# Three Sobel sums and four pair sums on GpSimd, the reciprocal root in accumulator banks, in a fused mixer and diffusion kernel

## Chip, cores and metric

The kernel runs on one core of one Trainium2 chip. The metric is the device time of one launch in microseconds (us). Three runs of the kernel before gave 24445.91, 24455.0 and 24457.65 us, so the median is 24455.0 us.

## What is computed

Two layers stand one after the other, each added to its input. Layer 0 is a state space mixer over tokens. The change does not touch it. Layer 1 is a diffusion layer over an image batch of 4 x 128 x 128 pixels with 256 channels. Cut to what matters:

```
gy, gx = _sobel(h)
Dx = 1.0 / (gy * gy / LAM2 + 1.0)
Dy = 1.0 / (gx * gx / LAM2 + 1.0)
...
Bx, By = (Dx * DT, Dy * DT)
E = (ux + vy) * DT
D = 1.0 / (1.0 + 2.0 * Bx + 2.0 * By)
cm_x, cp_x = (-Ax + 2.0 * Bx, Ax + 2.0 * Bx)
cm_y, cp_y = (-Ay + 2.0 * By, Ay + 2.0 * By)
for _ in range(K):          # K = 5
    prev = h
    h = D * (c0 * h0 - 2.0 * E * h + cm_x * jnp.roll(h, 1, axis=2) + cp_x * jnp.roll(h, -1, axis=2)
             + cm_y * jnp.roll(h, 1, axis=3) + cp_y * jnp.roll(h, -1, axis=3))
    h = h + D * (2.0 * DT) * fsrc
    h0 = prev
return relu(bn(h))
```

`Ax` and `Ay` come from two 3x3 depthwise convolutions, a batch norm and a relu. `_sobel` is the sum over rows and columns with weights 1, 2, 1 of a difference, on a padded image.

## The kernel before

The channels lie on the 128 partitions, in two halves (index k). Channels p of both halves are neighbours, so a roll over channels by one is partly an exchange of the halves and partly a shift over partitions. The image is cut into 128 units: 4 images times 32 strips of 4 rows. One unit is 2 x 4 x 128 = 1024 float32 values for each partition. Every engine runs its own hand-written list, `prep(0)`, then `period(u)` for each of the 128 units, then `finish`. Engines meet only at semaphores. There is no scheduler: the order in each `period` is the order on the engine.

In period u, the five time steps of unit u run, and the coefficients of unit u+1 are made between them. Four engines share a time step:

- VectorE (DVE) multiplies the state with the coefficients: `near_products` (line 1587, 2048 values: the parts OWN and SAME of `q_mid`), `far_products` (L1594, the part MOVED), `side_pair` (L1601 to L1606, `q_right` and `q_left`), and in steps 1 to 3 `old_product` (L1615). `add_up` then adds the OWN part (L1623) and the side part (L1627) to the new state, which lies in accumulator banks (`state_ps`).
- TensorE (PE) adds the channel terms into the same banks with four matmuls for each step (`channel_terms`): SAME crosswise (L1722, L1723), MOVED shifted over partitions (L1725, L1726). Between the steps it does the convolutions of the next unit, nine taps at a time (L1750), the exchange `swirl` and `shift`, and the transposes of the finished unit (L1777).
- GpSimd (POOL) subtracts the two side products (`merge_sides`, L1524), adds the source in steps 2 to 4 (`add_source`, L1519), and makes coefficients. `rows(u+2)` (L1466, L1468, L1471) makes the row sums and row differences from which the Sobel terms come; `add_residual` (L1529) closes unit u-1.
- ScalarE (ACT) seeds two state banks (`seed`, L1345), normalizes the input (`norm`, L1319), squares the Sobel terms (`squares`, L1349, L1351, and L1354 which starts the denominator), and takes the reciprocal root by Ln (L1359) and Exp (L1361), each behind a table load.

Made for unit u+1 in period u, on VectorE: `sobel` (L1640, L1645, L1646) stands in step 0 between the side pair and `add_up`. `denominator` (L1652) stands behind `add_up` of step 0. `diffusivities` (L1657, L1659, L1661, L1662, L1664) stands in step 1 between `old_product` and `add_up`. The tiles `den`, `rec`, `sqy` and `sqx` of these lie in SBUF. `work_a` and `work_b` are accumulator banks of the two convolutions.

`add_up` of step it waits for `acc_mm` (the four matmuls), from step 2 on for `own_sourced` (GpSimd added the source to OWN), and for `sides_merged`.

Of the kernel before, what the change touches and what calls it, by code (L numbers as in the profile page):

```python
# [11 lines left out]
P = 128  # L12
# [1041 lines left out]
def diffusion_layer(nc, a, ctx, ident, minus_half, x1_mv, B, H, W, C):  # L1054
# [117 lines left out]
    sqy = sb("sqy", [P, KC, ROWS, W])  # L1172
    sqx = sb("sqx", [P, KC, ROWS, W])
# [27 lines left out]
    LAST = K_STEPS - 1  # L1201

# [26 lines left out]
    seeded = signal("seeded", 2)  # L1229
    acc_mm = signal("acc_mm", K_STEPS)  # L1230
# [81 lines left out]
    def _(act):  # L1312
# [34 lines left out]
        def squares(u):  # L1347
            wait(act, sobel_done, u, 2)
            nc.scalar.activation(flat(sqy[:]), flat(sqy[:]), ACT.Square, scale=0.5).then_inc(squared.sem, 1)  # L1349
            wait(act, sobel_done, u, 3)  # L1350
            nc.scalar.activation(flat(sqx[:]), flat(sqx[:]), ACT.Square, scale=0.5).then_inc(squared.sem, 1)  # L1351
            wait(act, squared, u, 2)
            wait(act, dd_done, u - 1, 4)
            nc.scalar.activation(flat(den[:]), flat(sqx[:]), ACT.Copy, bias=1.0 + 2 * DT).then_inc(den_x.sem, 1)  # L1354

        def first_reciprocal(u):
# [4 lines left out]
            nc.scalar.activation(flat(rec[:]), flat(rec[:]), ACT.Exp, bias=root_bias[:], scale=-1.0  # L1361
                                 ).then_inc(rec_done.sem, 1)
# [95 lines left out]
    def _(pool):  # L1458
# [14 lines left out]

        def channel_product(u):
# [6 lines left out]
        def channel_sums(u, par):  # L1481

            same = c_mid[:, par, SAME]
            wait(pool, chan_done, u, 1)
            tt(same[:, 1], chan[:, 0], sqy[:, 0], ALU.subtract).then_inc(chan_done.sem, 1)
            tt(same[:, 0], chan[:, 1], sqy[:, 1], ALU.add).then_inc(chan_done.sem, 1)
            wait(pool, chan_done, u, 3)
            tt(chan[:, 1], chan[:, 1], sqy[:, 1], ALU.subtract).then_inc(chan_done.sem, 1)
            tt(chan[:, 0], chan[:, 0], sqy[:, 0], ALU.add).then_inc(chan_done.sem, 1)

        def side_factors(u, par):
# [28 lines left out]

        def merge_sides(u, it):
# [9 lines left out]
        def prep(u, par):  # L1531
            rows(u, par)
            channel_product(u)
# [4 lines left out]
            rows(u + 1, 1 - par)  # L1538

# [29 lines left out]
    def _(dve):  # L1569
# [47 lines left out]
        def add_up(u, it):  # L1617
# [15 lines left out]
        def sobel(u):  # L1633

            def shifted(t, j):
                return t[:, :, :, j:j + W].rearrange(cells)

            wait(dve, rows_done, u, 2)
            wait(dve, chan_done, u - 1, 5)
            stt(sqy[:].rearrange(cells), shifted(row_dif, 1), 2.0, shifted(row_dif, 0), ALU.mult, ALU.add  # L1640
                ).then_inc(sobel_done.sem, 1)
# [222 lines left out]
```

## Time and profile before

| | |
|---|---|
| median of three runs | 24455.0 us |
| profiled execution, its own time | 24447.79 us |
| span of the profiled execution | 24446.0 us |
| granted TensorE clock, mean | 0.971 |
| layer 1 (from the first near product of unit 0) | from 16140.5 us to the end |
| one period of layer 1 | 64.84 us |

Lines are read so: a start in us from the beginning of the span, a duration in us, the engine, the line of the kernel, what is written and read, and in brackets how long the engine stood idle before the instruction and whose end released it. The start is that at which the engine took the instruction up, so an instruction that is held up inside reads as a long duration.

### The profile page before, as it was taken

How to read it: one execution, taken by the hardware profiler on the slowest of the kernel's cores; microseconds unless marked ns; L12 is line 12 of the kernel's file. 1: busy time of each engine (PE TensorE's matmuls, PEld its weight loads, DVE VectorE, ACT ScalarE, POOL GpSimd, SP SyncE). 2: the span in 40 equal slices, each digit the busy share in tenths (PEclk: the TensorE clock that was granted, in tenths of full speed). 3: DMA queues.
4: the chain of work that ended last, by engine and by line, in shares of the span. 5: the costliest groups of instructions: out<-in, count | busy, mean ns of one | idle time of the engine just before them, and what ended most of it. 6: DMA issues, size and time to landing. Idle time of an engine off the chain costs nothing. (4 is left out here: it accounts for less than half of the span.)

```text
span 24446.0 us, 200601 instructions
## 1 busy us (share of the span) xinstructions
PE 21464.0 (88%) x56604; PEld 9732.6 (40%) x56604; DVE 22686.3 (93%) x19425; ACT 13728.1 (56%) x26642; POOL 19885.0 (81%) x10627
## 2 busy tenths in 40 slices
PE   3888888888888888888888888888889898888988
PEld 1444444444444444444444444433333333333333
DVE  7999999999999999999999999979999999999999
ACT  2666666666666666666666666633433334343343
POOL 3888888888888888888888888867777777777776
PEclk9999999999999999999999999999999999999999
DMA  3222222222222222222222222210000000000000
GB/s 148 83 82 82 82 82 82 83 82 82 82 82 82 84 82 82 81 82 82 82 82 83 83 81 82 83 38 27 27 30 27 30 27 30 27 27 30 27 30 24
DMA packets 474969, 1597.12 MB, mean 65 GB/s; under 512 B 37904, under 2 KB 237968, under 8 KB 338688
## 3 DMA queue, kind: packets, MB, share of 16 engines
q1 hardware_dynamic: 473856, 1584.29, 18.3%
q8 instruction: 453, 7.42, 0.1%
q14 instruction: 660, 5.41, 0.1%
HBM read 1445.74 MB, written 138.41 MB: 65 GB/s over the span
## 5 line engine op out<-in xcount | busy, mean ns | idle before, releaser
L532 POOL TENSOR_TENSOR hc<-hh,c_wide 128x1024 f32<-128x1024 f32 x4096 | 9625.9, 2358 | 1516.3 <-DVE hh L789 1500.2
L789 DVE TENSOR_TENSOR_SCAN hh<-dA_ps,hh 128x1024 f32<-128x1024 f32 x4096 | 9348.1, 2282 | 338.2 <-ACT dA_ps L584 338.2
L877 PE MATMUL y_ps<-hc,ident 128*128 128x512 f32 x13312 | 6427.0, 607 | 0.1
L584 ACT ACTIVATE dA_ps<-delta,decay 128x511 f32<-128x511 f32 x8192 | 5316.5, 681 | 1842.8 <-DVE hh L789 1827.0
L780 DVE TENSOR_TENSOR hh<-du,B_ps 128x1022 f32<-128x1022 f32 x4096 | 4923.0, 1202 | 689.8 <-PE B_ps L864 592.1
L877 PEld LDWEIGHTS y_ps<-hc,ident 128*128 128x128 f32 x13312 | 2589.7, 195 | 2411.6 <-issue 2261.2
L864 PE MATMUL B_ps<-bc,select 96*128 96x512 bf16 x4096 | 1619.4, 395 | 651.3 <-DVE hh L780 643.8
L1519 POOL TENSOR_TENSOR q_mid<-q_mid,src 128x1024 f32<-128x1024 f32 x384 | 907.8, 2364 | 1385.9 <-DVE q_mid L1587 1385.9
L910 PE MATMUL G<-xi,conv_of 128*128 128x512 f32 x4096 | 1947.9, 597 | 99.1 <-ACT z L691 69.2
L1750 PE MATMUL work_a<-sn,taps 128*128 128x508 f32 (+2 forms) x4608 | 2008.6, 588 | 15.7
L1750 PE MATMUL work_b<-sn,taps 128*128 128x508 f32 (+2 forms) x4608 | 2002.4, 587 | 3.4 <-ACT sn L1319 3.4
L538 POOL TENSOR_TENSOR hc<-hc 128x1024 f32<-128x1024 f32 x768 | 1810.7, 2358 | 60.2
L1524 POOL TENSOR_TENSOR q_right<-q_right,q_left 128x1024 f32<-128x1024 f32 x512 | 1320.4, 2579 | 488.4 <-DVE q_left L1606 488.4
L1722 PE MATMUL state_ps<-q_mid,ident 128*128 128x512 f32 x1280 | 770.7, 688 | 875.3 <-DVE q_mid L1587 868.8
L1587 DVE TENSOR_TENSOR q_mid<-c_mid,state_ps 128x2048 f32<-128x2048 f32 x640 | 1462.0, 2284 | 30.8 <-DVE state_ps L1631 0.5
L1750 PEld LDWEIGHTS work_a<-sn,taps 128*128 128x128 f32 x4608 | 858.5, 188 | 1144.1 <-issue 1131.4
L1750 PEld LDWEIGHTS work_b<-sn,taps 128*128 128x128 f32 x4608 | 869.2, 189 | 1095.0 <-issue 1078.7
L898 PE MATMUL G<-xnT,in_w 128*128 128x512 f32 x2048 | 1095.9, 661 | 195.9 <-ACT xnT L607 152.9
L864 PEld LDWEIGHTS B_ps<-bc,select 96*128 96x128 bf16 x4096 | 401.7, 98 | 2073.7 <-DVE hh L780 1524.9
L910 PEld LDWEIGHTS G<-xi,conv_of 128*128 128x128 f32 x4096 | 755.3, 189 | 1043.0 <-issue 969.1
L1386 ACT ACTIVATE ax<-work_a,bn_b,bn_s 128x512 f32<-128x512 f32 x256 | 197.0, 769 | 1646.9 <-PE work_a L1750 1646.9
L961 PE MATMUL G<-out_w,xs 128*128 128x256 f32 x4096 | 1065.5, 383 | 59.2 <-ACT z L691 58.0
(200 smaller groups left out, 35151.2 us busy)
## 6 DMA issues: line engine op xcount, KB each, us to landing
c_wide<-c_dram SPq DMA_DIRECT2D x1024, 1024.0 KB, 4.6
xh<-x_dram SPq DMA_DIRECT2D x240, 384.0 KB, 4.7
stat_x<-in_x SPq DMA_DIRECT2D x32, 2048.0 KB, 8.3
xt<-in_x SPq DMA_DIRECT2D x128, 512.0 KB, 5.8
xr<-in_x SPq DMA_DIRECT2D x128, 512.0 KB, 5.8
x_dram<-x SPq DMA_DIRECT2D x128, 512.0 KB, 6.7
xres<-x_dram SPq DMA_DIRECT2D x128, 512.0 KB, 5.6
out<-ot SPq DMA_DIRECT2D x128, 512.0 KB, 3.2
```

The lines of the kernel that those rows point to most:

```text
L532: tt(hc[:, v % HC], hh[:, v % HH], c_wide[:, v // CG % 2, v % CG].unsqueeze(1).broadcast_to([P, MH, T]), ALU.mult).then_inc(hC_done.sem, 1)
L538: tt(hc[:, v % HC], hc[:, v % HC], hc[:, (v - 1) % HC], ALU.add).then_inc(pair_summed.sem, 1)
L584: last = nc.scalar.activation(dA_ps[:, v % 2, k, 1:T], delta[:, t % 2, m, 1:T], ACT.Exp, scale=decay[:, m, n:n + 1])
L780: tt(hh[:, v % HH, :, 1:T], du[:, t % 2, half, 1:T], B_ps[:, 1:T].unsqueeze(1).broadcast_to([P, MH, T - 1]), ALU.mult).then_inc(dBu_done.s ...
L789: nc.vector.tensor_tensor_scan(states, dA_ps[:, v % 2].rearrange("p k t -> p (k t)"), states, 0.0, ALU.mult, ALU.add).then_inc(scan_done.s ...
L864: nc.tensor.matmul(B_ps[:], select[:, n, :], bc3[:, t % 2], start=True, stop=True).then_inc(B_ready.sem, 1)
L877: last = nc.tensor.matmul(y_ps[:, k], ident[:], hc[:, v % HC, k], start=(n == 0), stop=(n == N - 1))
L898: last = nc.tensor.matmul(G[:], in_w[:, k, m * P:(m + 1) * P], xnT[:, t % 3, k], start=(k == 0), stop=(k == KC - 1))
L910: last = nc.tensor.matmul(G[:], conv_of[:, m, tap, :], xi[:, m, tap:tap + T], start=(tap == 0), stop=(tap == TAPS - 1))
L1524: tt(flat(q_right[:]), flat(q_right[:]), flat(q_left[:]), ALU.subtract).then_inc(sides_merged.sem, 1)
L1587: tt(q_mid[:, 0:2].rearrange("p c k r w -> p c (k r w)"), c_mid[:, par, 0:2].rearrange("p c k r w -> p c (k r w)"), twice(h), ALU.mult).th ...
L1750: mm = nc.tensor.matmul(out[:, k, r0:r1, w0:w1], taps[:, conv, k, 3 * i + j, :], sn[:, par, k, r0 + i:r1 + i, w0 + j:w1 + j], start=(n == ...
```

## The change

Three things are changed, all in layer 1.

1. VectorE's three Sobel instructions are gone. GpSimd has three in their place: `sobel(u+2)` makes `dif_two`, the sum of neighbouring columns of `row_dif`, and `sobel_ends(u+2)` makes `sqy` as the sum of neighbouring columns of `dif_two`, and `sqx` as a difference of `row_sum`. They run one unit further ahead, so `sqy` and `sqx` now have two buffers each. On ScalarE `squares(u+1)` moves to the front, between `seed(u, 0)` and `norm(u+2)`. On VectorE `denominator(u+1)` moves to the place of the Sobel instructions, ahead of `add_up(u, 0)`.
2. The reciprocal root goes to `work_b`, accumulator banks, instead of `rec` in SBUF: ScalarE's Exp writes it there, and four of VectorE's five `diffusivities` instructions read or write it there. The Exp has to wait until `flux_c` has read the convolution in `work_b`, so `flux_c` moves between Ln and Exp.
3. In steps 0 and 1 the SAME part is added to OWN crosswise by GpSimd (`merge_same`, two instructions of 512 values a step) instead of by two matmuls on TensorE. `add_up` of these steps waits for it.

```
+        def first_exponential(u):
+            wait(act, den_log, u, 1)
+            wait(act, ay_done, u, 1)
+            nc.scalar.activation(flat(work_b[:]), flat(rec[:]), ACT.Exp, bias=root_bias[:], scale=-1.0
                                  ).then_inc(rec_done.sem, 1)
...
@@ scalar period @@
             seed(u, 0)
+            if prepares:
+                squares(u + 1, 1 - par)
             if ahead:
                 norm(u + 2, par)
             seed(u, 1)
             if prepares:
-                squares(u + 1)
-                first_reciprocal(u + 1)
+                first_logarithm(u + 1)
                 flux_c(u + 1)
+                first_exponential(u + 1)
...
@@ gpsimd @@
+        def sobel(u, par):
+            wait(pool, rows_done, u, 3)
+            tt(dif_two[:, :, :, 0:W + 1].rearrange(cells), row_dif[:, :, :, 0:W + 1].rearrange(cells),
+               row_dif[:, :, :, 1:W + 2].rearrange(cells), ALU.add).then_inc(sobel_done.sem, 1)
+        def sobel_ends(u, par):
...
+            tt(sqy[:, par].rearrange(cells), dif_two[:, :, :, 0:W].rearrange(cells),
+               dif_two[:, :, :, 1:W + 1].rearrange(cells), ALU.add).then_inc(sobel_done.sem, 1)
+            tt(sqx[:, par].rearrange(cells), row_sum[:, :, :, 2:W + 2].rearrange(cells),
+               row_sum[:, :, :, 0:W].rearrange(cells), ALU.subtract).then_inc(sobel_done.sem, 1)
...
+        def merge_same(u, it):
+            wait(pool, near_done, u, it + 1)
+            own, same = q_mid[:, OWN], q_mid[:, SAME]
+            tt(own[:, 0], own[:, 0], same[:, 1], ALU.add).then_inc(same_merged.sem, 1)
+            tt(own[:, 1], own[:, 1], same[:, 0], ALU.subtract).then_inc(same_merged.sem, 1)
...
@@ vector @@
+            if it < SAME_STEPS:
+                wait(dve, same_merged, u, 2 * it + 2)
             tt(new, new, flat(q_mid[:, OWN]), ALU.add).then_inc(sums.sem, 1)
...
             wait(dve, rec_done, u, 1)
-            stt(flat(den[:]), flat(den[:]), -4 * DT * DT, flat(rec[:]), ALU.add, ALU.mult).then_inc(coef.sem, 1)
+            stt(flat(den[:]), flat(den[:]), -4 * DT * DT, flat(work_b[:]), ALU.add, ALU.mult).then_inc(coef.sem, 1)
...
             if prepares:
-                sobel(u + 1)
+                denominator(u + 1, 1 - par)
             add_up(u, 0)
-            if prepares:
-                denominator(u + 1)
...
@@ tensor @@
+            if it >= SAME_STEPS:
+                wait(pe, near_done, u, it + 1)
```

On VectorE, step 0 of a period in the middle of layer 1, before; `den<-sqy,den` is the denominator:

```order
L1587 TENSOR_TENSOR q_mid<-c_mid,state_ps 128x2048
L1594 TENSOR_TENSOR q_mid<-c_mid,state_ps 128x1024
L1601 TENSOR_TENSOR q_right<-c_right,state_ps 128x8x127
L1603 TENSOR_TENSOR q_right<-c_right,state_ps 128x8
L1604 TENSOR_TENSOR q_left<-c_left,state_ps 128x8x127
L1606 TENSOR_TENSOR q_left<-c_left,state_ps 128x8
L1640 SCALAR_TENSOR_TENSOR sqy<-row_dif 128x1024
L1645 TENSOR_TENSOR sqy<-sqy,row_dif 128x1024
L1646 TENSOR_TENSOR sqx<-row_sum 128x1024
L1623 TENSOR_TENSOR state_ps<-state_ps,q_mid 128x1024
L1627 TENSOR_TENSOR state_ps<-state_ps,q_right 128x1024
L1652 SCALAR_TENSOR_TENSOR den<-sqy,den 128x1024
```

The same place in the changed kernel:

```order
L1633 TENSOR_TENSOR q_mid<-c_mid,state_ps 128x2048
L1640 TENSOR_TENSOR q_mid<-c_mid,state_ps 128x1024
L1647 TENSOR_TENSOR q_right<-c_right,state_ps 128x8x127
L1649 TENSOR_TENSOR q_right<-c_right,state_ps 128x8
L1650 TENSOR_TENSOR q_left<-c_left,state_ps 128x8x127
L1652 TENSOR_TENSOR q_left<-c_left,state_ps 128x8
L1684 SCALAR_TENSOR_TENSOR den<-sqy,den 128x1024
L1671 TENSOR_TENSOR state_ps<-state_ps,q_mid 128x1024
L1675 TENSOR_TENSOR state_ps<-state_ps,q_right 128x1024
```

Three instructions are gone, and the denominator now stands ahead of the two additions.

On GpSimd, from the side merge of step 0 to the source addition of step 2, before:

```order
L1524 TENSOR_TENSOR q_right<-q_right,q_left 128x1024
L1466 TENSOR_TENSOR row_two<-sn 128x1300
L1468 TENSOR_TENSOR row_dif<-sn 128x1040
L1471 TENSOR_TENSOR row_sum<-row_two 128x1040
L1524 TENSOR_TENSOR q_right<-q_right,q_left 128x1024
L1519 TENSOR_TENSOR q_mid<-q_mid,src 128x1024
```

The same stretch in the changed kernel, from the first `merge_same`; `q_mid<-q_mid` of 512 values is `merge_same`, and behind the last row the source addition of step 2 follows:

```order
L1555 TENSOR_TENSOR q_mid<-q_mid 128x512
L1556 TENSOR_TENSOR q_mid<-q_mid 128x512
L1561 TENSOR_TENSOR q_right<-q_right,q_left 128x1024
L1477 TENSOR_TENSOR row_two<-sn 128x1300
L1479 TENSOR_TENSOR row_dif<-sn 128x1040
L1482 TENSOR_TENSOR row_sum<-row_two 128x1040
L1489 TENSOR_TENSOR dif_two<-row_dif 128x8x129
L1555 TENSOR_TENSOR q_mid<-q_mid 128x512
L1556 TENSOR_TENSOR q_mid<-q_mid 128x512
L1561 TENSOR_TENSOR q_right<-q_right,q_left 128x1024
L1499 TENSOR_TENSOR sqy<-dif_two 128x1024
L1501 TENSOR_TENSOR sqx<-row_sum 128x1024
```

Seven instructions have come in: two ahead of each of the two side merges, `dif_two` behind the row sums, and two behind the second side merge.

## Rows read from the trace of the kernel before

**Rows 1.** The page: busy time of each engine, share of the span, instructions.

```profile
PE 21464.0 (88%) x56604; PEld 9732.6 (40%) x56604; DVE 22686.3 (93%) x19425; ACT 13728.1 (56%) x26642; POOL 19885.0 (81%) x10627
```

**Rows 2.** Instruction groups by line from 16200 us: count, busy us, mean ns, idle before.

```profile
L1645 DVE TENSOR_TENSOR sqy<-sqy,row_dif 128x1024 f32<-128x1024 f32 x126 | 397.3, 3153 | 17.1 <-DVE sqy L1640 0.5
```

**Rows 3.** Timeline of VectorE, step 0 of one period: start, duration, engine, line.

```profile
20036.78 2.29 DVE L1587 TENSOR_TENSOR q_mid<-c_mid,state_ps 128x2048 f32<-128x2048 f32 x1
...
20042.51 1.22 DVE L1640 SCALAR_TENSOR_TENSOR sqy<-row_dif 128x1024 f32<-128x1024 f32 x1
20043.86 3.15 DVE L1645 TENSOR_TENSOR sqy<-sqy,row_dif 128x1024 f32<-128x1024 f32 x1
...
20050.47 1.40 DVE L1652 SCALAR_TENSOR_TENSOR den<-sqy,den 128x1024 f32<-128x1024 f32 x1
20051.79 2.27 DVE L1587 TENSOR_TENSOR q_mid<-c_mid,state_ps 128x2048 f32<-128x2048 f32 x1
```

**Rows 4.** Timeline of VectorE, step 1 and the end of the same period.

```profile
20058.83 2.27 DVE L1657 SCALAR_TENSOR_TENSOR den<-den,rec 128x1024 f32<-128x1024 f32 x1
20061.14 1.22 DVE L1659 SCALAR_TENSOR_TENSOR rec<-den,rec 128x1024 f32<-128x1024 f32 x1
...
20064.79 1.23 DVE L1664 TENSOR_TENSOR den<-sqx,sqy 128x1024 f32<-128x1024 f32 x1
...
20068.46 2.29 DVE L1587 TENSOR_TENSOR q_mid<-c_mid,state_ps 128x2048 f32<-128x2048 f32 x1
...
20097.72 1.23 DVE L1623 TENSOR_TENSOR state_ps<-state_ps,q_mid 128x1024 f32<-128x1024 f32 x1 [0.82 <-PE state_ps L1726]
...
20101.62 2.29 DVE L1587 TENSOR_TENSOR q_mid<-c_mid,state_ps 128x2048 f32<-128x2048 f32 x1
```

**Rows 5.** Timeline of GpSimd in the same period.

```profile
20038.21 2.38 POOL L1529 TENSOR_TENSOR fo<-fo,xres 128x1024 f32<-128x1024 f32 x1 [1.60 <-ACT fo L1409]
20042.68 3.25 POOL L1524 TENSOR_TENSOR q_right<-q_right,q_left 128x1024 f32<-128x1024 f32 x1 [2.09 <-DVE q_left L1606]
20048.29 2.49 POOL L1466 TENSOR_TENSOR row_two<-sn 128x1300 f32<-128x1300 f32 x1 [2.36 <-DVE sqx L1646]
20050.74 3.38 POOL L1468 TENSOR_TENSOR row_dif<-sn 128x1040 f32<-128x1040 f32 x1
20054.08 2.02 POOL L1471 TENSOR_TENSOR row_sum<-row_two 128x1040 f32<-128x1040 f32 x1
...
20070.82 2.36 POOL L1519 TENSOR_TENSOR q_mid<-q_mid,src 128x1024 f32<-128x1024 f32 x1 [10.80 <-DVE q_mid L1587]
...
20077.76 1.29 POOL L1485 TENSOR_TENSOR c_mid<-chan,sqy 128x512 f32<-128x512 f32 x1
...
20087.44 2.19 POOL L1495 TENSOR_TENSOR c_right<-dd,ax 128x1024 f32<-128x1024 f32 x1
```

**Rows 6.** Timeline of GpSimd ahead of the first period, VectorE idle.

```profile
16084.21 2.38 POOL L1468 TENSOR_TENSOR row_dif<-sn 128x1040 f32<-128x1040 f32 x1
```

**Rows 7.** Timeline of ScalarE in the period of rows 3.

```profile
20038.22 1.02 ACT L1345 COPY state_ps<-src 128x1024 f32<-128x1024 f32 x1
...
20049.27 1.06 ACT L1354 ACTIVATE den<-sqx 128x1024 f32<-128x1024 f32 x1
...
20054.36 1.15 ACT L1361 ACTIVATE rec<-rec,root_bias 128x1024 f32<-128x1024 f32 x1
20055.42 1.43 ACT L1397 ACTIVATE ay<-work_b,bn_b,bn_s 128x512 f32<-128x512 f32 x2
20056.74 1.12 ACT L1417 COPY ot<-work_a 128x512 f32<-128x512 f32 x2
```

**Rows 8.** Timeline of TensorE in the same period.

```profile
20043.80 7.85 PE L1750 MATMUL work_b<-sn,taps 128*128 128x512 f32 x18
...
20070.89 1.76 PE L1722 MATMUL state_ps<-q_mid,ident 128*128 128x512 f32 x2 [4.96 <-DVE q_mid L1587]
```

**Rows 9.** Timeline of TensorE in an earlier period with a shorter pause.

```profile
18108.56 2.04 PE L1722 MATMUL state_ps<-q_mid,ident 128*128 128x512 f32 x2 [2.96 <-DVE q_mid L1587]
```

More of the change, by code:

```diff
@@ L1171, in diffusion_layer @@
     row_dif = sb("row_dif", [P, KC, ROWS, W + 2])
-    sqy = sb("sqy", [P, KC, ROWS, W])
-    sqx = sb("sqx", [P, KC, ROWS, W])
+    dif_two = sb("dif_two", [P, KC, ROWS, W + 2])
+    sqy = sb("sqy", [P, 2, KC, ROWS, W])
+    sqx = sb("sqx", [P, 2, KC, ROWS, W])
     den = sb("den", [P, KC, ROWS, W])
@@ L1201, in diffusion_layer @@
     LAST = K_STEPS - 1
+    SAME_STEPS = 2
     xh_loaded = signal("xh_loaded", 32)
@@ L1532, in prep @@
             rows(u, par)
+            sobel(u, par)
+            sobel_ends(u, par)
             channel_product(u)
@@ L1538, in prep @@
             rows(u + 1, 1 - par)
+            sobel(u + 1, 1 - par)
+            sobel_ends(u + 1, 1 - par)
         def finish(u):
@@ L1546, in period @@
                 add_residual(u - 1)
+            merge_same(u, 0)
             merge_sides(u, 0)
@@ L1549, in period @@
                 rows(u + 2, par)
+                sobel(u + 2, par)
+            merge_same(u, 1)
             merge_sides(u, 1)
+            if ahead:
+                sobel_ends(u + 2, par)
             add_source(u, par, 2)
@@ L1631, in add_up @@
                 tt(new, new, flat(q_left[:]), ALU.subtract).then_inc(h_done.sem, 1)
[L1633 to L1641, printed above, removed]
-            wait(dve, rows_done, u, 3)
-            wait(dve, side_done, u - 1, 3)
-            wait(dve, sobel_done, u, 1)
-            tt(sqy[:].rearrange(cells), sqy[:].rearrange(cells), shifted(row_dif, 2), ALU.add).then_inc(sobel_done.sem, 1)
-            tt(sqx[:].rearrange(cells), shifted(row_sum, 2), shifted(row_sum, 0), ALU.subtract
-               ).then_inc(sobel_done.sem, 1)
@@ L1649, in denominator, with diffusivities @@
-        def denominator(u):
+        def denominator(u, par):
             wait(dve, den_x, u, 1)
-            stt(flat(den[:]), flat(sqy[:]), 1.0 + 2 * DT, flat(den[:]), ALU.add, ALU.mult).then_inc(coef.sem, 1)
-        def diffusivities(u):
+            stt(flat(den[:]), flat(sqy[:, par]), 1.0 + 2 * DT, flat(den[:]), ALU.add, ALU.mult).then_inc(coef.sem, 1)
+        def diffusivities(u, par):
+            qy, qx = flat(sqy[:, par]), flat(sqx[:, par])
             wait(dve, rec_done, u, 1)
-            stt(flat(den[:]), flat(den[:]), -4 * DT * DT, flat(rec[:]), ALU.add, ALU.mult).then_inc(coef.sem, 1)
+            stt(flat(den[:]), flat(den[:]), -4 * DT * DT, flat(work_b[:]), ALU.add, ALU.mult).then_inc(coef.sem, 1)
@@ L1658, in diffusivities @@
             wait(dve, coef, u, 2)
-            stt(flat(rec[:]), flat(den[:]), 2 * ROOT, flat(rec[:]), ALU.subtract, ALU.mult).then_inc(coef.sem, 1)
+            stt(flat(work_b[:]), flat(den[:]), 2 * ROOT, flat(work_b[:]), ALU.subtract, ALU.mult).then_inc(coef.sem, 1)
             wait(dve, coef, u, 3)
-            stt(flat(sqx[:]), flat(sqx[:]), 1.0, flat(rec[:]), ALU.add, ALU.mult).then_inc(coef.sem, 1)
-            stt(flat(sqy[:]), flat(sqy[:]), 1.0, flat(rec[:]), ALU.add, ALU.mult).then_inc(coef.sem, 1)
+            stt(qx, qx, 1.0, flat(work_b[:]), ALU.add, ALU.mult).then_inc(coef.sem, 1)
@@ L1663, in diffusivities @@
+            stt(qy, qy, 1.0, flat(work_b[:]), ALU.add, ALU.mult).then_inc(coef.sem, 1)
             wait(dve, coef, u, 5)
-            tt(flat(den[:]), flat(sqx[:]), flat(sqy[:]), ALU.add).then_inc(coef.sem, 1)
+            tt(flat(den[:]), qx, qy, ALU.add).then_inc(coef.sem, 1)
         def own_factor(u, par):
@@ L1672, in prep @@
         def prep(u, par):
-            sobel(u)
-            denominator(u)
-            diffusivities(u)
+            denominator(u, par)
+            diffusivities(u, par)
             own_factor(u, par)
```

45 lines of the change are left out of this document (26 added, 19 removed).

## Prediction

> **What bounds the kernel now.** I read the page first: VectorE is busy 93% of the span, TensorE 88%, GpSimd 81% [rows 1]. Layer 0 is not touched, so only layer 1 counts. Its groups show about 126 equal repeats of one period [rows 2], so the timeline of a single period stands for all. From one first near product (20036.78) to the next (20101.62) it takes 64.84 us: step 0 lasts 15.01 us (to 20051.79), step 1 lasts 16.67 us (to 20068.46), steps 2 to 4 together 33.16 us [rows 3, 4]. 128 such periods follow one another through VectorE.
>
> In steps 0 and 1 VectorE hardly stands idle: its own list bounds them, the Sobel instructions and `diffusivities` with it. In steps 2 to 4 it is GpSimd that sets the pace from 20070.82 on, with TensorE 0.82 us behind it at the end [rows 4, 5]. Just before that, GpSimd is idle for 10.80 us [rows 5]. That is the room into which the change moves work.
>
> A second thing is to be seen in the long durations. The addition L1645 takes 3.15 us (3.153 on average over 126) where its neighbour takes 1.22 [rows 2, 3]. It was taken up at 20043.86 while GpSimd's side merge ran to 20045.93, and it ended 1.08 us after that. The merge itself took 3.25 where a GpSimd instruction of its size takes 2.36 (L1519): L1640 had begun first, ended at 20043.73, and the merge ended 2.20 us later [rows 3, 5]. In the same way L1657 takes 2.27 us against 1.22 of its neighbour, and `row_dif` 3.38 us behind the denominator, against 2.38 when VectorE was idle [rows 4 to 6]. So a VectorE instruction with both inputs in SBUF and a GpSimd instruction exclude each other, and the one that is held needs its usual time less about 0.13 us once the other ends. VectorE instructions that read a bank and SBUF, such as the near product at 2.29 and 2.27 us, do not react to GpSimd.
>
> The Trainium skill says the same as a rule ("SBUF — State Buffer", section "Who interferes with whom"): VectorE with two SBUF inputs and a GpSimd instruction that reads SBUF share an exclusive port. The trace agrees, 3.15 us against 1.22.
>
> **Step 0, worked out.** Times are from the first near product.
> - VectorE: the Sobel instructions, which began at 5.73 (20042.51), are gone. The denominator takes their place. Its input is ready: on ScalarE the seed starts at 1.44, and three squares of 1.06 us behind it end near 5.6 [rows 7]. The Sobel terms for them were made a period earlier.
> - GpSimd: `add_residual` runs to 3.81 as before [rows 5]. Then the two halves of `merge_same`, 1.29 us each with an overlap of 0.05 (priced by L1485, of the same size), run to 6.29. The denominator is held by them until 6.29 and ends at 7.37. The side merge is held by it in turn and ends 2.20 later, at 9.57.
> - VectorE's first addition is hidden behind that merge. The second starts 0.12 after it (time from GpSimd to VectorE) and takes 1.26 to the next near product: 10.95.
>
> TensorE is not late here: it has two matmuls fewer, and its four before took only 3.4 us. Step 0 falls from 15.01 to 10.95, a gain of **4.06 us**. All of it is now set by the GpSimd chain residual, same, side.
>
> **Step 1, worked out.** VectorE reaches `diffusivities` 7.04 after the near product as before (20051.79 to 20058.83), at 17.99. Is the reciprocal root there? The convolution starts 1.7 earlier than at 20043.80 and ends near 13.2, then come `flux_c` and Exp (together 3.5 at most of their own time, or 2.4 where they overlap) and a table load (an estimate of 1.4: from 20050.33 to 20054.36 stand two loads and one Ln of 1.15) [rows 7, 8]. That is 17.0 to 18.1, so it just fits; if late, 0.1 us. The first of the five now reads a bank and takes 1.26, not 2.31: that is 1.05 saved. The fifth (`den` from `sqx` and `sqy`) still has both inputs in SBUF. It is taken up 1.26 + 3.65 later, at 22.90 [rows 4].
>
> Meanwhile GpSimd runs without a pause from 9.52: `row_two` 2.45, `row_dif` 2.34, `row_sum` 1.98 plus 0.14 for its own new wait, `dif_two`, two halves 2.48, side merge 2.35. No Sobel instruction of GpSimd is in the trace. The nearest row is L1495, of eight rows of 128 with one padded input: 2.19 us. The bounds are 2.02 (`row_sum`) and 3.0, which is 2.38 with some more for the uneven rows [rows 5, 6]. With 2.19 the side merge ends at 23.40. The fifth instruction is held 0.5 us until then and ends at 24.48, and the next near product starts 2.44 later, at 26.92. Step 1 is 15.97 instead of 16.67: **0.70 us**.
>
> **Steps 2 to 4.** GpSimd must be free when the near product of step 2 ends, at 29.2. The two `sobel_ends` start behind the held fifth instruction: 24.48 + 2.06 + 2.14 = 28.7. So 0.5 us of the 10.80 are left and nothing moves. TensorE's pause ahead of that near product shrinks. Its convolution waits for the copy `ot` (1.12) behind Exp, to 18.1, and ends near 25.9: a pause of 3.3 instead of 4.96. After 4.96 the pair of matmuls takes 1.76 instead of about 1.0 us, at the lower clock [rows 8]. After a pause of 2.96 it was 2.04 [rows 9], and it was slow behind all five pauses of about 3 us that I found. So I take the clock to fall as before, and the 33.16 us stay. The matmuls removed in steps 0 and 1 (3.4 us) lie beside VectorE and give nothing of their own.
>
> **The sum.** 4.06 + 0.70 = 4.76 us a period, 127 times (the last unit prepares nothing) = 605 us. The preparation ahead of the first period gets about 7 us longer, with six Sobel instructions on GpSimd. 24447.8 - 605 + 7 = 23850. The median of the runs lies 7 above the profiled execution: **23857 us**.
>
> A rule speaks against the change. The Trainium skill ("GPSIMD Engine Reference", section "Engine selection") says to keep elementwise work on VectorE, GpSimd being about 2 times slower. The trace agrees on the price, 2.36 against 1.22 us. If the end hung on summed engine time, GpSimd's 11.5 more against VectorE's 6.6 less would be a loss, but the idle 10.80 decides.
>
> **Rivals.**
> - *The clock holds.* The pause of 3.3 us may end before it costs anything. Then TensorE no longer ends step 4 late, and GpSimd does: 0.82 us more a period [rows 4], 5.58 x 127 = 709, so 23753.
> - *Worse meeting on the port, or slower Sobel instructions.* If GpSimd is over 0.5 us earlier, or VectorE as much later, at the fifth instruction, the first `sobel_ends` begins ahead of it and holds it for 1.6 us more: a period of 61.7, so 24056. If the three Sobel instructions take 3.0 us each, 0.8 comes through `dif_two` and about 1.0 through `sobel_ends`, which then overruns the near product: much the same time.
> - *The bank does not free the port* (the change does not do what it says; slower than before). The trace has no instruction of the three-operand kind with a bank as input. If the four that read `work_b` are held by GpSimd all the same, each waits out one GpSimd instruction in a run that has no pause: 4 x 2.2 = 8.8 us, a period of about 68.9 and 24960 us. It decides from three of the four held, since the gain is 4.76. Against it: the near product and L1623 keep 2.29 and 1.23 beside a busy GpSimd.
> - *GpSimd keeps the port between two of its own instructions*, so that the denominator waits for several: 2.3 a piece, slower from three on. Against it: the denominator was taken up at 20050.47 during `row_two` and got the port ahead of `row_dif`, which was next [rows 3, 5].
> - *No change:* some new wait of 4.5 us a period. I see none.
>
> **How the numbers follow.** Forecast as worked out, between 23810 and 23930 by the Sobel price 2.02 to 2.4: 0.60. Clock holds: 0.13. Port or Sobel price: 0.19. Slower, by the two port rivals: 0.05. Within 0.2%: 0.03. The range from 23730 to 24060 takes in the first three. 0.2% (49 us) is about what a measurement of this kernel can tell. Faster 0.92, same 0.03, slower 0.05.
>
> **What would show it.** In the changed trace: near products 0 to 1 some 11.0 apart and 1 to 2 some 16.0, the rest 33.2. The denominator 1.6 us and the side merge behind it 3.2 us long. The `work_b` instructions at 1.22 beside a busy GpSimd, the fifth at 1.7. GpSimd's Sobel instructions at 2.2, and its pause ahead of the source addition of step 2 down to 0.5. The pair of matmuls behind the pause still near 1.8. The fifth instruction over 3 us, or a Sobel instruction over 2.5, would show the second rival. Any `work_b` instruction over 2 us would show the third.

## The result and the profile after

| | median us | lowest to highest |
|---|---|---|
| before, beside it | 24454.4 | 24445.9 to 24457.7 |
| after | 23846.2 | 23838.7 to 23859.1 |

The ratio is 0.9752 (95% interval 0.9735 to 0.9769): 608 us faster. The forecast was a time of 23857 us. The profiled execution took 23838.72 us, its span is 23836.9 us, and the mean granted clock is 0.971, as before.

The page shows how the engine times moved, against [rows 1]. VectorE has 782 us less, GpSimd 1344 us more, and the whole is still shorter.

```profile
PE 21010.7 (88%) x55580; PEld 9522.8 (40%) x55580; DVE 21904.5 (92%) x19041; ACT 13700.0 (57%) x26642; POOL 21228.9 (89%) x11523
```

All step times below are distances between the starts of near products, as means over the 126 periods from the second to the last but one of each kernel's trace.

| us | step 0 | step 1 | steps 2, 3, 4 | period (lowest to highest) |
|---|---|---|---|---|
| before | 15.01 | 16.67 | 10.74, 10.76, 11.67 | 64.84 (64.03 to 65.65) |
| forecast | 10.95 | 15.97 | 33.16 together | 60.08 |
| after | 10.95 | 15.70 | 10.98, 10.63, 11.71 | 59.97 (59.01 to 61.17) |

In the timeline of VectorE the near products (L1633) mark the steps of one period, the first from 20004.71 to 20020.41 being step 1. This part answers to [rows 3, 4].

```profile
20004.71 2.29 DVE L1633 TENSOR_TENSOR q_mid<-c_mid,state_ps 128x2048 f32<-128x2048 f32 x1
...
20011.77 1.21 DVE L1690 SCALAR_TENSOR_TENSOR den<-den,work_b 128x1024 f32<-128x1024 f32 x1
20013.02 1.23 DVE L1692 SCALAR_TENSOR_TENSOR work_b<-den,work_b 128x1024 f32<-128x1024 f32 x1
20014.28 1.22 DVE L1694 SCALAR_TENSOR_TENSOR sqx<-sqx,work_b 128x1024 f32<-128x1024 f32 x1
20015.42 1.21 DVE L1695 SCALAR_TENSOR_TENSOR sqy<-sqy,work_b 128x1024 f32<-128x1024 f32 x1
20016.67 1.30 DVE L1697 TENSOR_TENSOR den<-sqx,sqy 128x1024 f32<-128x1024 f32 x1
...
20020.41 2.29 DVE L1633 TENSOR_TENSOR q_mid<-c_mid,state_ps 128x2048 f32<-128x2048 f32 x1
...
20054.67 2.29 DVE L1633 TENSOR_TENSOR q_mid<-c_mid,state_ps 128x2048 f32<-128x2048 f32 x1
...
20060.40 1.62 DVE L1684 SCALAR_TENSOR_TENSOR den<-sqy,den 128x1024 f32<-128x1024 f32 x1
...
20064.35 1.23 DVE L1675 TENSOR_TENSOR state_ps<-state_ps,q_right 128x1024 f32<-128x1024 f32 x1 [1.18 <-POOL q_right L1561]
20065.62 2.29 DVE L1633 TENSOR_TENSOR q_mid<-c_mid,state_ps 128x2048 f32<-128x2048 f32 x1
```

And GpSimd in the same stretch, which answers to [rows 5]:

```profile
20010.21 1.91 POOL L1489 TENSOR_TENSOR dif_two<-row_dif 128x1032 f32<-128x1032 f32 x1
...
20014.53 2.36 POOL L1561 TENSOR_TENSOR q_right<-q_right,q_left 128x1024 f32<-128x1024 f32 x1
20016.85 2.87 POOL L1499 TENSOR_TENSOR sqy<-dif_two 128x1024 f32<-128x1024 f32 x1
20019.68 1.89 POOL L1501 TENSOR_TENSOR sqx<-row_sum 128x1024 f32<-128x1024 f32 x1
20022.78 2.36 POOL L1549 TENSOR_TENSOR q_mid<-q_mid,src 128x1024 f32<-128x1024 f32 x1 [1.21 <-DVE q_mid L1633]
...
20056.10 2.38 POOL L1566 TENSOR_TENSOR fo<-fo,xres 128x1024 f32<-128x1024 f32 x1 [1.98 <-ACT fo L1417]
20058.42 1.29 POOL L1555 TENSOR_TENSOR q_mid<-q_mid 128x512 f32<-128x512 f32 x1
20059.65 1.29 POOL L1556 TENSOR_TENSOR q_mid<-q_mid 128x512 f32<-128x512 f32 x1
20060.88 3.36 POOL L1561 TENSOR_TENSOR q_right<-q_right,q_left 128x1024 f32<-128x1024 f32 x1
```

In step 0 (from 20054.67) GpSimd runs residual, two halves of SAME, side merge without a gap, and VectorE's second addition waits 1.18 us for the merge. The denominator is held to 1.62 by the halves, and holds the merge to 3.36 in turn. In step 1 the instructions that read `work_b` take 1.21 to 1.23 us although GpSimd is busy beside all of them. The pause of GpSimd ahead of the source addition of step 2 has shrunk from 10.80 to 1.21 us.

TensorE has a pause of about 3.4 us ahead of step 2 in 119 of the periods. Two of the pauses, in its timeline, answering to [rows 8]:

```profile
16487.43 1.10 PE L1753 MATMUL state_ps<-q_mid,ident 128*128 128x512 f32 x2 [3.46 <-DVE q_mid L1633]
16488.36 1.02 PE L1754 MATMUL state_ps<-q_mid,neg_one 128*128 128x512 f32 x2
...
20022.85 2.05 PE L1753 MATMUL state_ps<-q_mid,ident 128*128 128x512 f32 x2 [3.45 <-DVE q_mid L1633]
20024.69 1.91 PE L1754 MATMUL state_ps<-q_mid,neg_one 128*128 128x512 f32 x2
```

The two pauses are equal, and the convolution ahead of each reads the same (18 matmuls in 7.92 us, behind an idle time of 1.25 and 1.24), but the first pair behind them takes 1.10 us in one place and 2.05 in the other. The busy time of the engines in the stretches behind (stretch, its length, then busy us and count of PE, PEld, DVE, ACT and POOL) has the granted clock as the number after POOL's: 1.00 in the first and 0.60 in the last, so a part of the last ran at the lower of the two levels (1.2 GHz). The stretch between them lies behind a third pause, of 3.43 us, where the first pair took 1.10 us and the clock fell all the same (0.79).

```profile
16487.00:16491.00 4.00, 3.57 (x9) 1.69 (x10) 3.97 (x7) 0.64 (x3) 3.64 (x2) 1.00 0.02 4
16367.00:16375.00 8.00, 7.00 (x13) 3.06 (x14) 6.84 (x8) 1.21 (x4) 7.07 (x4) 0.79 0.00 0
20022.00:20030.00 8.00, 7.15 (x10) 3.09 (x11) 6.11 (x8) 1.06 (x3) 7.22 (x4) 0.60 0.01 3
```

Of the 119 pauses of 3.43 to 3.48 us, 85 were followed by a slow first pair (over 1.3 us) and 34 were not. But a first pair of plain length does not mean that the clock held. In 15 of the 34 it fell 0.8 to 1.4 us after the pair had begun, as in the stretch of 0.79. So there are three kinds of periods, by the granted clock behind the pause: 19 without a fall last 59.03 us on average, 65 with a shorter time at the low level last 59.70, and 35 in which it lasts twice as long (as in the stretch of 0.60) last 60.98. This is why the period now scatters over 2.2 us. It was near 64.8 in 106 of 126 periods before.

### The profile page after: what moved, and what is told of

Read it like the earlier page. It is cut to its first block and busy times, and to the rows that moved or that the text cites. A ratio compares the mean times of both kernels' runs of the same rounds, so it can differ in the third digit from the quotient of the medians.

```text
span 23836.9 us, 199450 instructions
## 1 busy us (share of the span) xinstructions
PE 21010.7 (88%) x55580; PEld 9522.8 (40%) x55580; DVE 21904.5 (92%) x19041; ACT 13700.0 (57%) x26642; POOL 21228.9 (89%) x11523
## 5 line engine op out<-in xcount | busy, mean ns | idle before, releaser
L1633 DVE TENSOR_TENSOR q_mid<-c_mid,state_ps 128x2048 f32<-128x2048 f32 x640 | 1463.7, 2287 | 34.8
L1671 DVE TENSOR_TENSOR state_ps<-state_ps,q_mid 128x1024 f32<-128x1024 f32 x640 | 785.2, 1227 | 364.0 <-PE state_ps L1757 342.4
```

The lines of the kernel that those rows point to most:

```text
L1633: tt(q_mid[:, 0:2].rearrange("p c k r w -> p c (k r w)"), c_mid[:, par, 0:2].rearrange("p c k r w -> p c (k r w)"), twice(h), ALU.mult).th ...
```

## The experiments

The theory: step 0 now hangs on the GpSimd chain, step 1 on VectorE's list, whose `work_b` reads the banks have taken off the shared port, and steps 2 to 4 partly on the lower clock behind TensorE's pause. The experiments leave out one part at a time, move one instruction of the chain, fill the pause, and then go on where the chain and the port still cost something.

**The changed kernel once more**, run beside three of the variants below: part 3 left out, the residual moved, the pause filled.

> The changed kernel once more, beside the three variants that are compared with it. Expected: 23846 us give or take 15, and the same mixture of periods as in its first trace, about 59.0 to 61.2 us with a mean near 60.0, since step 0 (10.95 us) and step 1 (15.70 us) repeat to 0.02 us and only steps 2 to 4 vary, between 32.4 and 34.5 us.

Measured: 23851.7 us (23845.1 to 23856.2), ratio 0.9757 (0.9742 to 0.9771), a period of 59.99 with the same steps. The result repeats.

**Without part 2: the root in SBUF.**

```
-            nc.scalar.activation(flat(work_b[:]), flat(rec[:]), ACT.Exp, ...
+            nc.scalar.activation(flat(rec[:]), flat(rec[:]), ACT.Exp, ...
...
-            stt(flat(den[:]), flat(den[:]), -4 * DT * DT, flat(work_b[:]), ...
+            stt(flat(den[:]), flat(den[:]), -4 * DT * DT, flat(rec[:]), ...
...  (the three instructions behind it in the same way)
```

> The changed kernel without its second part: the reciprocal root stands in SBUF again, in the tile rec; the order of all instructions stays. Theory A (a VectorE instruction with both inputs in SBUF and a GpSimd instruction exclude each other, and a bank as input frees it): all five coefficient instructions of step 1 wait out the rest of a GpSimd instruction each, since GpSimd runs without a pause there, and hold the next one in turn. Step 1 grows from 15.70 to about 21.6 us, the period to about 66 us, and the time to about 24590 us: slower than the kernel before. Theory B (the bank only spared the one collision of the kernel before, 1.05 us): step 1 grows to 16.8 us, about 23980 us.

Measured: 24596.8 us (24596.6 to 24608.2), ratio 1.0063 (1.0040 to 1.0085): slower than before the change. Step 1 is 21.42 us instead of 15.70, and step 0 stays at 10.95. The five instructions in VectorE's timeline:

```profile
20002.98 1.41 DVE L1690 SCALAR_TENSOR_TENSOR den<-den,rec 128x1024 f32<-128x1024 f32 x1
20004.42 2.17 DVE L1692 SCALAR_TENSOR_TENSOR rec<-den,rec 128x1024 f32<-128x1024 f32 x1
20006.63 2.17 DVE L1694 SCALAR_TENSOR_TENSOR sqx<-sqx,rec 128x1024 f32<-128x1024 f32 x1
20008.72 3.37 DVE L1695 SCALAR_TENSOR_TENSOR sqy<-sqy,rec 128x1024 f32<-128x1024 f32 x1
20012.12 2.80 DVE L1697 TENSOR_TENSOR den<-sqx,sqy 128x1024 f32<-128x1024 f32 x1
```

They take 11.92 us, where four times about 1.22 and once 1.30 make 6.2 in the changed kernel. That is 5.7 more, and step 1 grew by 5.72. GpSimd suffers at the same places, in its timeline:

```profile
20003.26 2.25 POOL L1555 TENSOR_TENSOR q_mid<-q_mid 128x512 f32<-128x512 f32 x1
...
20007.68 3.32 POOL L1561 TENSOR_TENSOR q_right<-q_right,q_left 128x1024 f32<-128x1024 f32 x1
```

A half of SAME takes 2.25 instead of 1.29. The two engines take turns on the port, one instruction each. So parts 1 and 3 without part 2 would have been a loss of 0.6%. This is the price of the prediction's rival that the bank doesn't free the port: 745 us between the two kernels, 148 of them on the far side of no change. The Trainium skill ("SBUF — State Buffer", section "Who interferes with whom") has VectorE's second SBUF input as what shares a port with GpSimd. This pair of kernels agrees: with only one input moved to a bank, the third instruction (L1694) goes from 2.17 to 1.22 us.

**Without part 1: Sobel left on VectorE**, parts 2 and 3 alone. Against the kernel before:

```
+        def first_exponential(u):
+            nc.scalar.activation(flat(work_b[:]), flat(rec[:]), ACT.Exp, ...
...
-            stt(flat(den[:]), flat(den[:]), -4 * DT * DT, flat(rec[:]), ...
+            stt(flat(den[:]), flat(den[:]), -4 * DT * DT, flat(work_b[:]), ...
...
@@ gpsimd period @@
+            merge_same(u, 0)
             merge_sides(u, 0)
...
+            merge_same(u, 1)
             merge_sides(u, 1)
...
@@ tensor, channel_terms @@
+            if it >= SAME_STEPS:
```

> The kernel before with the second and third part of the change, but not the first: the Sobel instructions stay on VectorE in step 0. Theory A (VectorE's Sobel instructions bound step 0, and the move of them is what pays): step 0 stays near 15.0 to 15.5 us (merge_same ahead of the side merge moves its collision with the Sobel instructions), step 1 falls from 16.67 to about 15.6 us, a period of about 64.4 us and 24390 us. Theory B (merge_same by itself shortens step 0, because two matmuls fewer are waited for): step 0 falls by 1.7 us, about 24100 us.

Measured: 24347.6 us (24332.8 to 24362.1), ratio 0.9958 (0.9942 to 0.9974). Step 0 is 15.41, step 1 is 15.61, steps 2 to 4 are 33.07. Step 0 is 0.40 longer than before: the halves of SAME hold the first Sobel instruction (1.62 against 1.22). Step 1 has the whole gain of the banks, 1.06. In VectorE's timeline the second Sobel instruction is still held as in [rows 3]:

```profile
20001.52 1.62 DVE L1659 SCALAR_TENSOR_TENSOR sqy<-row_dif 128x1024 f32<-128x1024 f32 x1
20003.27 3.16 DVE L1664 TENSOR_TENSOR sqy<-sqy,row_dif 128x1024 f32<-128x1024 f32 x1
```

Part 1 is thus worth 24347.6 - 23851.7 = 496 us on top of the others (the kernel before, run beside each, differs by 2 us). The Trainium skill ("GPSIMD Engine Reference", section "Engine selection") would have left these elementwise instructions on VectorE. Here that costs the 496 us, although GpSimd needs 1.91, 2.88 and 1.89 us for the three.

**Without part 3: SAME again by TensorE.**

```
-    SAME_STEPS = 2
+    SAME_STEPS = 0
...
-            merge_same(u, 0)
             merge_sides(u, 0)
...
-            merge_same(u, 1)
             merge_sides(u, 1)
```

> The changed kernel without its third part: the SAME terms of steps 0 and 1 are again added by two matmuls on TensorE, and GpSimd has no merge_same. Theory A (merge_same lies on the GpSimd chain that now sets step 0, and TensorE had room): step 0 falls from 10.95 to about 10.5 us, since the denominator gets the port at once and holds the side merge to 9.2; step 1 rises to about 17.0 because GpSimd is 2.5 us earlier and its sobel_ends now hold the fifth instruction for about 0.9 us. TensorE's pause shrinks to about 3.1 us. A period of 59.6 with the clock held and 60.7 without, so 23800 to 23940 us: the third part gives nothing or next to nothing. Theory B (fewer matmuls are what the gain comes from): 127 x 3.4 us slower, 24280 us.

Measured: 23884.1 us (23881.8 to 23899.6), ratio 0.9772 (0.9757 to 0.9786), a period of 60.37. Part 3 gives 32 us (0.14%): the runs of the two kernels don't overlap, though their intervals against the kernel before do. The steps say more: step 0 is 10.54, shorter by 0.41, step 1 is 16.94, longer by 1.24, and steps 2 to 4 are 32.89, shorter by 0.43. So 2.53 us less on GpSimd shorten the chain of step 0 by only 0.41. Its timeline shows why:

```profile
20023.56 3.27 POOL L1561 TENSOR_TENSOR q_right<-q_right,q_left 128x1024 f32<-128x1024 f32 x1 [2.10 <-DVE q_left L1650]
```

The merge now waits 2.10 for the side products, which VectorE makes, and is then still held by the denominator. In step 1, VectorE's timeline shows two new losses:

```profile
20035.87 1.22 DVE L1688 SCALAR_TENSOR_TENSOR den<-den,work_b 128x1024 f32<-128x1024 f32 x1 [0.51 <-ACT work_b L1369]
...
20040.77 1.94 DVE L1695 TENSOR_TENSOR den<-sqx,sqy 128x1024 f32<-128x1024 f32 x1
```

The root is late by 0.51. TensorE has four matmuls more in these two steps, and the near product of step 1 comes 0.41 earlier; which of the two makes it late was not tried by itself. And the instruction with two SBUF inputs meets a GpSimd instruction at a worse point, 1.94 instead of 1.30.

**The residual behind the side merge.** If the chain residual, SAME, side sets step 0, taking the residual out of it must shorten the step.

```
-            if finishes:
-                add_residual(u - 1)
             merge_same(u, 0)
             merge_sides(u, 0)
+            if finishes:
+                add_residual(u - 1)
```

> The changed kernel with one thing moved: GpSimd adds the residual behind the side merge of step 0 instead of ahead of merge_same. Theory A (denominator, fifth coefficient instruction and GpSimd exclude each other on a port, and the order in which they meet decides): the denominator begins before the side merge instead of in the middle of merge_same, step 0 falls from 10.95 to about 10.5 us; but in step 1 GpSimd is about 1.1 us later against VectorE, and the fifth coefficient instruction (1.30 us long now) has to wait for most of a side merge, so that step 1 grows from 15.70 to about 16.8 us. A period 0.6 us longer, about 23920 us. Theory B (step 0 is bound by the GpSimd chain residual, same, side, and nothing else changes): step 0 falls by 0.4 to 0.5 us, step 1 stays at 15.70, about 23790 us.

Measured: 24034.4 us (24027.5 to 24036.6), ratio 0.9831 (0.9817 to 0.9846): slower than the changed kernel by 183 us, where my theory said about 23920. Step 0 is 10.54 as expected, and step 1 is 16.84 as expected, but not by the expected way. In VectorE's timeline the fifth instruction is not held:

```profile
20062.81 1.30 DVE L1697 TENSOR_TENSOR den<-sqx,sqy 128x1024 f32<-128x1024 f32 x1
...
20066.42 1.23 DVE L1675 TENSOR_TENSOR state_ps<-state_ps,q_right 128x1024 f32<-128x1024 f32 x1 [1.17 <-POOL q_right L1561]
```

It gets the port just ahead of the side merge. In GpSimd's timeline the merge is held instead, and the second addition waits 1.17 us for it:

```profile
20062.97 3.34 POOL L1561 TENSOR_TENSOR q_right<-q_right,q_left 128x1024 f32<-128x1024 f32 x1
```

What I had missed is steps 2 to 4: 34.04 us instead of 33.32. The convolutions end where they did, but the near product of step 2 comes 0.73 later (10.54 + 16.84 against 10.95 + 15.70), and so TensorE's pause grows to 4.15 to 4.24 us. Behind a pause of that length the first pair was slow in 120 of 120 periods. TensorE's timeline has one of them:

```profile
20131.24 2.04 PE L1753 MATMUL state_ps<-q_mid,ident 128*128 128x512 f32 x2 [4.17 <-DVE q_mid L1633]
20133.07 1.91 PE L1754 MATMUL state_ps<-q_mid,neg_one 128*128 128x512 f32 x2
```

**TensorE kept busy in the pause.** If the lower clock behind the pause costs what the steps say, three matmuls without use (into an accumulator half that the next convolution starts anew) remove it.

```
+        def keep_awake(n):
+            for _ in range(n):
+                nc.tensor.matmul(work_a[:, 1], ident[:], taps[:, 0, 0, 0:ROWS].rearrange("p i w -> p i w"),
+                                 start=True, stop=True)
...
             channel_terms(u, 1)
             conv(0, 0, 9)
+            if prepares:
+                keep_awake(3)
             channel_terms(u, 2)
```

> The changed kernel with three more matmuls of 512 columns on TensorE, written to the idle accumulator bank behind the nine taps that precede the channel terms of step 2. They fill 2.6 of the 3.45 us of TensorE's pause there; what they write is overwritten. Theory A (the varying steps 2 to 4 are TensorE's lower clock behind that pause): the pair of matmuls behind it takes 1.1 us in every period, all periods become like the shortest ones seen, 59.03 us, and the time falls by 127 x (59.97 - 59.03) = 119 us to about 23727. Theory B (GpSimd sets the pace of steps 2 to 4 and the clock does not matter): no change, 23846. Theory C (more matmuls just make TensorE later): up to 127 x 2.6 = 330 us slower.

Measured: 23718.7 us (23710.2 to 23723.4), ratio 0.9701 (0.9685 to 0.9718), 133 us less than the changed kernel beside it. The mean clock is 0.980. The period is 59.02 (58.99 to 59.17), so the scatter is gone too. In TensorE's timeline (three float32 matmuls show as x6):

```profile
20025.35 2.74 PE L1814 MATMUL work_a<-taps,ident 128*128 128x512 f32 x6
20028.94 1.10 PE L1753 MATMUL state_ps<-q_mid,ident 128*128 128x512 f32 x2 [0.86 <-DVE q_mid L1633]
```

Behind the remaining pause of 0.85 to 0.89 us no pair of 119 was slow. Steps 2 to 4 fall from 33.32 to 32.38. The clock is the cause of the scatter, and costs 0.97 us a period on average.

**The same in the kernel before**, with `keep_awake(4)` at the same place.

> The kernel before, with four matmuls of 512 columns in TensorE's pause of 4.96 us ahead of step 2, nothing else. Theory A (the lower clock behind that pause is what makes TensorE 0.82 us late in step 4 in the kernel before too): steps 2 to 4 fall from 33.17 to 32.4 us, the period from 64.84 to about 64.05, the time to about 24355 us. Theory B: no change, 24455 us.

Measured: 24351.6 us (24342.2 to 24357.2), ratio 0.9960 (0.9946 to 0.9974), a period of 64.09. TensorE's timeline, with the pause of [rows 8] filled:

```profile
20011.40 3.60 PE L1783 MATMUL work_a<-taps,ident 128*128 128x512 f32 x8
20015.20 1.10 PE L1722 MATMUL state_ps<-q_mid,ident 128*128 128x512 f32 x2 [0.20 <-DVE q_mid L1587]
```

Steps 2 to 4 are 32.40 here and 32.38 in the changed kernel with its pause filled. So with this pause filled, the change leaves these steps as they were, and its own effect is 24351.6 - 23718.7 = 633 us, 5.07 us a period, all but 0.02 of it in steps 0 and 1. (The kernel before, run beside each, differs by 8 us, so 625 to 633.) The clock still falls in step 1 of this run: 45 of the 116 pauses of 2.60 to 2.67 us ahead of step 1 have a slow first pair. Yet step 1 stays at 16.67, so the falls there cost nothing.

**The denominator's first input in a bank.** Step 0 still has the denominator and the side merge holding each other (1.62 and 3.36). What part 2 did for the root is done here for the denominator: ScalarE writes its first half to the convolution bank `work_a` instead of `den`, and TensorE waits for the denominator before it uses the bank again. ScalarE's wait for the old `den` passes to VectorE.

```
-            nc.scalar.activation(flat(den[:]), qx, ACT.Copy, bias=1.0 + 2 * DT)...
+            nc.scalar.activation(flat(work_a[:]), qx, ACT.Copy, bias=1.0 + 2 * DT)...
...
-            stt(flat(den[:]), flat(sqy[:, par]), 1.0 + 2 * DT, flat(den[:]), ...
+            stt(flat(den[:]), flat(sqy[:, par]), 1.0 + 2 * DT, flat(work_a[:]), ...
...
@@ tensor: ahead of convolution 0 and of the transposes of `finish_T` @@
+                    wait(pe, coef, u, 1)
```

> The changed kernel with one thing more: the first half of the denominator goes from ScalarE to the accumulator bank work_a, which lies idle then, so that VectorE's denominator instruction has only one input in SBUF. Theory A (the denominator loses 0.5 us to merge_same on the port and then costs the side merge about 1.0 us): it takes 1.2 instead of 1.62 us, the side merge behind it 2.35 instead of 3.36, and step 0 falls from 10.95 to 10.0 us. Steps 1 stays near 15.7. TensorE's pause ahead of step 2 shrinks from 3.45 to about 2.5 us. A period of 58.0 us with the clock held, up to 59.9 without: 23590 to 23710 us. Theory B (the port costs nothing that is waited for): no change, 23850 us.

Measured: 23621.5 us (23612.8 to 23628.0), ratio 0.9661 (0.9647 to 0.9675). Step 0 is 9.97 instead of 10.95, step 1 is 15.73. Steps 2 to 4 together fall from 33.32 to 32.49. TensorE's pause ahead of step 2 is now 2.46 to 2.50 us in 39 periods (5 slow), as forecast, but 0.75 to 0.80 in 77 (none slow). Those 77 were not foreseen, and its timeline shows where they come from:

```profile
16699.13 9.62 PE L1783 MATMUL work_a<-sn,taps 128*128 128x512 f32 x18 [1.91 <-ACT ot L1425]
```

The clock now falls inside the convolution ahead of the pause, behind an idle time of only 1.91 us. The convolution takes 9.62 us instead of 7.92 and fills the pause, and step 1 stays at 15.73, so nobody waits for it there. How much of the gain in steps 2 to 4 the shorter pause would have given without this is open.

**The same, with two matmuls in the pause.**

> The same, and two matmuls of 512 columns on TensorE in its pause ahead of step 2, as in the run with three. Theory A: both gains add up, since one lies in step 0 and the other in steps 2 to 4: step 0 at 10.0, step 1 at 15.7, steps 2 to 4 at 32.4 in every period, 58.0 us, and a time of about 23590 us. Theory B (TensorE becomes the bound with the extra matmuls, or the earlier near product finds GpSimd still at work): over 23650 us.

Measured: 23600.1 us (23592.6 to 23610.2), ratio 0.9653 (0.9638 to 0.9667), a period of 58.12. It is the fastest kernel here, 1.0% under the changed one, though only 21 us ahead of the one without the fill. In VectorE's timeline the denominator takes its plain time, and the wait for the merge has gone from 1.18 to 0.62:

```profile
20046.84 1.23 DVE L1671 TENSOR_TENSOR state_ps<-state_ps,q_mid 128x1024 f32<-128x1024 f32 x1 [1.14 <-POOL q_mid L1549]
...
20056.48 1.21 DVE L1685 SCALAR_TENSOR_TENSOR den<-sqy,work_a 128x1024 f32<-128x1024 f32 x1
...
20059.45 1.23 DVE L1675 TENSOR_TENSOR state_ps<-state_ps,q_right 128x1024 f32<-128x1024 f32 x1 [0.62 <-POOL q_right L1561]
```

The first of these rows is in step 4: GpSimd's source addition is what VectorE waits for there. In GpSimd's timeline the merge of step 0 is no longer held:

```profile
20056.96 2.39 POOL L1561 TENSOR_TENSOR q_right<-q_right,q_left 128x1024 f32<-128x1024 f32 x1
```

In the rows shown, VectorE waits for GpSimd at the end of step 0 and in step 4. That is where a further gain would have to be looked for.

## Why the prediction was right

**Step 0** was forecast at 10.95 and is 10.95, by the chain that was named. Denominator 1.62 (1.6 forecast), the merge behind it 3.36 (3.2), the addition 1.18 behind. The residual experiment shows the chain from the other side: without the residual in it the step falls to 10.54, where VectorE's side products set it.

**Step 1** was forecast at 15.97 and is 15.70. The terms that failed are the Sobel price and, with it, the hold of the fifth instruction. `dif_two` was priced at 2.19 from L1495 and measured 1.91, below the lower bound of 2.02. So the side merge ended 0.27 earlier (20016.89, which is 23.13 on the prediction's scale, not 23.40), the fifth instruction stood behind it for 0.22 (from 20016.67) and not for 0.5, and took 1.30 us. The rule that a held instruction needs its usual time less 0.13 gives 0.22 + 1.22 - 0.13 = 1.31. The 0.27 are the whole miss of this step. The rest of that meeting did not vanish: the fifth instruction holds `sqy<-dif_two` on GpSimd instead (2.87 against 1.89 without the hold), where nobody waits for it. The fear behind the second rival, that `sobel_ends` would get the port first, did not come true. The banks gave the gain of 1.05 that was put down for them (1.06 with Sobel left on VectorE).

**Steps 2 to 4** were forecast at 33.16 and are 33.32 on average. The step that failed in part is "I take the clock to fall as before", and that the mean came so near is partly luck. The clock fell behind 100 of the 119 pauses. The 19 others are the rival "the clock holds": steps 2 to 4 take 32.38 and the period 59.03, where the prediction had 59.26. Behind 65 pauses the time at the low level was as in most periods before, and steps 2 to 4 take 33.0 to 33.2, as forecast. Behind 35 it lasted twice as long, and they take 34.33. In the kernel before, the longer time stood behind 12 of 126 pauses. So the 35 took back more than the 19 saved. The granted clock of a stretch of the kernel before, which starts as far ahead of the pair as the last one of the result's stretches, is 0.79 against 0.60 and shows the shorter kind:

```profile
20070.00:20078.00 8.00, 7.11 (x13) 3.16 (x14) 6.82 (x9) 1.10 (x3) 7.18 (x4) 0.79 0.00 0
```

Filling the pause gives 0.97 us a period in the changed kernel, though 19 of its pauses cost nothing, against 0.75 (64.84 - 64.09) in the kernel before. Why the longer time comes more often now was not tried.

GpSimd's pause is 1.21, not 0.5, by the cheaper Sobel instructions.

**The preparation** cost about 12 us on the prediction's terms, not 7. The first near product starts at 16144.74 instead of 16140.53. The first step 0, in which VectorE waits 14.01 us for ScalarE's first half of the denominator, takes 24.74 instead of 20.88, where the forecast counted the gain of a full period for the first period too.

**The sum** of the measured terms: the 126 periods from the second to the last but one gain 614.3, the first near product and the first step 0 lose 4.2 and 3.9, the rest of the first period gains 0.6, and what stands behind the last but one period gains 2.3. That is 609.1, the difference of the two spans. The forecast of the profiled execution (23850 against 23838.7) is 11 us too high: 34 too high by step 1, 20 too low by steps 2 to 4, 5 too low by the preparation and 2 too high by the last period. So errors partly cancel in it.

**The rivals.** With the preparation and the shift of 7 us added as in the forecast, the terms of the second and third rival give 24063 and 24975, not 24056 and 24960. "The bank does not free the port" is refuted by 1.21 to 1.23 us on the four `work_b` instructions, and its mechanism priced by the root in SBUF: 24597 us, slower than before. "GpSimd keeps the port" is refuted by every held instruction: each got the port behind one GpSimd instruction, the longest one too (3.37 us with the root in SBUF, behind one side merge). "The clock holds" happened behind 19 of 119 pauses, as said. The statement that the matmuls of SAME give nothing of their own is nearly right: leaving part 3 out costs 32 us, and its steps show 1.24 lost in step 1 against 0.84 gained in the others.

The parts don't add up. Left out alone, they cost 496, 745 and 32 us, 1273 together, where the whole gives 608. Part 2 without part 1 gains little (101 us with part 3), but with the root in SBUF, six GpSimd instructions run beside the five VectorE instructions of step 1 on one port. No run has part 1 or part 2 alone: each of them was measured together with part 3.

## What to carry to other kernels

Before moving work to GpSimd, list the VectorE instructions with two SBUF inputs beside which it will run, and put one input of each into an accumulator bank that is free at that time: here the move was worth 608 us with it and minus 148 us without. Price a chain across both engines by taking turns, one instruction each, and ask of every shift of VectorE's work how long TensorE then stands idle ahead of its next critical matmul. If such a pause is filled with a few matmuls into an idle bank, the chain behind it gets shorter and its scatter goes: 133 and 102 us here, but 21 us where most of the pause had already gone.

## What the runs showed of the hardware

- A two-input GpSimd addition of 1024 values takes 2.36 us when both inputs are different whole tiles, but 1.89 to 1.91 when both are shifted columns of one tile (`sqx` 1.89, `dif_two` 1.91 for 1032 values). The shared tile alone is not the reason: `row_dif` subtracts shifted rows of one tile and takes 2.38 us for 1040 values with nothing to hold it [rows 6], but `row_sum`, of shifted rows too, 2.02 [rows 5]. No run here tells whether the shape or the addresses do it.
- The lower clock behind a pause of TensorE is not a matter of the pause's length alone. Slow first pairs (over 1.3 us), by length of the pause ahead:

| kernel, place | pause, us | slow first pairs |
|---|---|---|
| changed, pause filled, step 2 | 0.85 to 0.89 | 0 of 119 |
| before, step 1 | 1.7 to 2.0 | 0 of 118 |
| Sobel left on VectorE, step 2 | 1.78 to 2.25 | 0 of 49 |
| the same | 2.39 to 2.49 | 25 of 25 |
| denominator in a bank, step 2 | 2.46 to 2.50 | 5 of 39 |
| without part 3, step 2 | 2.58 to 2.62 | 17 of 80 |
| before, pause of step 2 filled, step 1 | 2.60 to 2.67 | 45 of 116 |
| before, step 1 | 2.94 to 3.10 | 6 of 6 |
| changed, step 2 | 3.43 to 3.48 | 85 of 119 |
| without part 3, step 2 | 3.47 to 3.67 | 39 of 39 |
| before, steps 1 and 2 | 4.13 to 4.31 | 4 of 8 |
| residual moved, step 2 | 4.15 to 4.24 | 120 of 120 |
| before, step 2 | 4.94 to 5.01 | 119 of 119 |

  Longer is not always worse, and the two pauses of the changed kernel shown above have like work ahead of them. What decides between them stays open: it was not tried. Nor is a slow first pair the whole of it. In the changed kernel 15 more falls began behind a first pair of plain length, and with the denominator's input in a bank the clock fell inside a convolution behind an idle time of 1.91 us.
- Three or four matmuls whose result nobody reads gave 133 us in the changed kernel and 102 us in the kernel before.
